# Second attention: the rows' weights spread across partitions by two float16 products in place of one float32 product

**Trace summary.** How to read it: one execution, slowest core, us unless ns; L and a number is a source line. 1 busy time by engine, 2 the same in 40 slices (tenths; PEclk the granted TensorE clock), 3 DMA queues, 4 the chain that set the end, 5 groups by cost and what they waited for, 6 DMA issues and landing times.

```text
span 633.2 us, 11458 instructions
## 1 busy us (share of the span) xinstructions
PE 572.0 (90%) x4367; PEld 370.6 (59%) x4367; DVE 470.1 (74%) x923; ACT 335.3 (53%) x655; POOL 368.6 (58%) x281
## 2 busy tenths in 40 slices
PE   8879999999899999698888998989899898989894
PEld 8426465555555554356645665767576575756673
DVE  4874989888989888987797766858667675767343
ACT  2515565655655655565156665556566555653440
POOL 5034565757566658642567769394766838666320
PEclk9958999999999999989999998989999898998997
DMA  3542513040404040104164542543354253243000
GB/s 115 137 121 58 152 49 91 34 105 19 118 6 123 7 116 1 51 2 147 49 162 98 147 97 62 134 99 103 92 127 113 56 147 85 62 98 94 5 0 16
DMA packets 20376, 52.19 MB, mean 82 GB/s; under 512 B 6167, under 2 KB 10072, under 8 KB 20258
## 3 DMA queue, kind: packets, MB, share of 16 engines
q1 hardware_dynamic: 19696, 50.56, 31.1%
q10 hardware_dynamic: 626, 0.90, 0.5%
HBM read 16.42 MB, written 0.23 MB: 26 GB/s over the span
## 4 chain that ended last, share of the span: by engine, by line
PE 64%; DVE 13%; issue 8%; POOL 7%; SPq 3%; DMA 3%; ACT 2%; POOLq 0%; DVEq 0%
PE banks L1437 10%; PE banks L1185 8%; PE banks L1225 7%; PE banks L1147 7%; PE banks L1423 6%; POOL arena L992 5%; PE banks L1400 4%; PE banks L1169 4%; PE banks L1128 4%; DVE arena L619 4%; PE banks L1131 3%; DVE arena L461 3%; SPq L794 2%; DMA arena<-arena 2%; PE banks L1447 2%
## 5 line engine op out<-in xcount | busy, mean ns | idle before, releaser
L619 DVE SCALAR_TENSOR_TENSOR arena<-banks,arena 128x500 f32<-128x500 f32 x192 | 129.9, 732 | 45.5 <-POOL arena L992 23.5
L461 DVE TENSOR_REDUCE arena<-banks 112x1 f32<-112x500 f32 x192 | 124.1, 674 | 33.0 <-PE banks L1147 32.0
L946 POOL TENSOR_TENSOR arena<-arena 125x896 f32<-125x896 f32 x48 | 100.5, 2093 | 35.7 <-ACT arena L1621 34.5
L992 POOL TENSOR_TENSOR arena<-arena 128x1500 f32<-128x1500 f32 x31 | 95.9, 3093 | 39.5 <-DMA arena<-arena 38.1
L1705 ACT ACTIVATE arena<-banks 125x448 f32<-125x448 f32 (+1 forms) x112 | 57.9, 517 | 104.5 <-PE banks L1423 102.8
L1621 ACT ACTIVATE arena<-banks 125x896 f32<-125x896 f32 x96 | 87.6, 913 | 14.1 <-PE banks L1169 13.1
L1437 PE MATMUL banks<-arena 125*128 125x224 f32 x360 | 92.8, 370 | 0.2 <-issue 0.2
L628 DVE TENSOR_REDUCE arena<-banks 120x2 f32<-120x1500 f32 (+1 forms) x32 | 56.9, 1778 | 32.4 <-PE banks L1400 23.5
L1147 PE MATMUL banks<-arena 96*112 96x500 f16 x192 | 73.2, 414 | 1.2 <-DMA arena<-arena 0.8
L1423 PEld LDWEIGHTS banks<-ident,arena 120*125 120x125 f32 (+1 forms) x416 | 59.9, 190 | 22.5 <-issue 10.5
L1225 PE MATMUL banks<-arena,wk_hi 128*128 128x500 f16 x192 | 58.4, 387 | 16.2 <-DVE arena L619 14.2
(11 more groups left out here) (195 smaller groups left out, 849.5 us busy)
## 6 DMA issues: line engine op xcount, KB each, us to landing
arena<-arena SPq DMA_DIRECT2D x124, 187.5 KB, 3.4
arena<-arena SPq DMA_DIRECT2D x96, 93.8 KB, 2.2
ctx_nat<-in_ctx SPq DMA_DIRECT2D x8, 672.0 KB
ctx_nat<-in_ctx SPq DMA_DIRECT2D x5, 750.0 KB
arena<-in_ctx SPq DMA_DIRECT2D x2, 750.0 KB
ctx_nat<-in_ctx SPq DMA_DIRECT2D x3, 250.0 KB
arena<-arena SPq DMA_DIRECT2D x2, 375.0 KB, 9.5
arena<-in_cos SPq DMA_DIRECT2D x1, 750.0 KB, 4.1
```

Of the source, the lines that this page charges most:

```text
L461: dve.tensor_reduce(max3[0:112, k // 3, k % 3:k % 3 + 1], bank[0:112, 0:NB], AX.X, ALU.max)\
L619: ins = dve.scalar_tensor_tensor(out=to, in0=bank, scalar=kb[:, a:a + 1], in1=table_j[:, cols_j], op0=ALU.add, op1=ALU.mult)
L946: pool.tensor_tensor(psum[0:KP], pt[0][0:KP] if k == 1 else psum[0:KP], pt[c % RING_P][0:KP], ALU.add).then_inc(pooled, 1)
L992: pool.tensor_tensor(kr[b.s][:, a, 0:S], kr[b.s][:, a, 0:S], us[a % 2], ALU.add)\
```

**Old kernel.**

| | before |
|---|---|
| median of three runs | 632.63 us (630.63 to 635.67) |
| profiled execution, its own time | 634.97 us |
| its span | 633.2 us |
| PE busy | 572.0 us (90%) |
| VectorE (DVE) busy | 470.1 us (74%) |
| GpSimd (POOL) busy | 368.6 us (58%) |
| ScalarE (ACT) busy | 335.3 us (53%) |
| mean granted TensorE clock | 0.956 |
| chain that ended last, by engine | PE 64%, DVE 13%, issue 8%, POOL 7% |

**Computes.**

```python
xn = layer_norm(x, gamma_x, beta_x)          # the context, 1500 rows
ln = layer_norm(latents, gamma_l, beta_l)    # the tokens, 56 rows
q = (ln @ Wq)                                # scaled by 64 ** -0.5
k = concat(rope_rotate_k(xn @ Wk), ln @ Wk)  # 1556 keys
v = concat(xn @ Wv, ln @ Wv)
attn = softmax(einsum('bhid,bhjd->bhij', q, k))
out = einsum('bhij,bhjd->bhid', attn, v) @ Wo
```

**Modification.** On GpSimd the reciprocal of the row sum is multiplied by 1024 before it goes into the weight; the four weights of a row are then copied to float16 (`high`), the rest is taken as a second float16 (`low`), and both are laid out on diagonals, in place of the one float32 array: two arrays of 120x448 float16 in the same bytes. On PE two float16 matmuls against float16 ones, accumulated in the same bank, stand in place of the one float32 matmul. ScalarE's copy out of PSUM multiplies by 1/1024. Two constants are set once, ahead of the second attention.

```diff
+        upscale, at = carve(at, (2,))
+        ones_h, at = carve(at, (128,), F16)
+        halves, at = carve(at, (2, 2, 4), F16)
...
-        v, at = carve(at, (4, 2 * Q))
-        wdiag = [nrm_t[:].rearrange("p (a b) -> p a b", a=4), v]
+        v, at = carve(at, (8 * Q,))
+        wdiag = [w.bitcast(F16).rearrange("p (h a b) -> p h a b", h=2, a=4) for w in (nrm_t[:], v)]
...
@@ weigh_c(b, g), GpSimd @@
                 pool.tensor_tensor(whole[0:ROWS], whole[0:ROWS], neg_one[0:ROWS], ALU.pow).then_inc(weight_step, 1)
+                m = 3 * (2 * b.n + g)
                 pool.wait_ge(weight_step, n + 3)
+                pool.tensor_tensor(whole[0:ROWS], whole[0:ROWS], upscale[0:ROWS], ALU.mult).then_inc(split_step, 1)
+                pool.wait_ge(split_step, m + 1)
                 pool.tensor_tensor(weight[0:ROWS, g], away[0:ROWS, g],
                                    whole[0:ROWS].unsqueeze(1).broadcast_to([ROWS, 2, 2]), ALU.mult)\
                     .then_inc(weight_step, 1)
                 pool.wait_ge(weight_step, n + 4)
+                each = weight[0:ROWS, g].rearrange("p a b -> p (a b)")
+                high, low = halves[0:ROWS, g, 0], halves[0:ROWS, g, 1]
+                pool.tensor_copy(high, each).then_inc(split_step, 1)
+                pool.wait_ge(split_step, m + 2)
+                pool.tensor_tensor(low, each, high, ALU.subtract).then_inc(split_step, 1)
+                pool.wait_ge(split_step, m + 3)
...
-                pool.tensor_tensor(wdiag[g][0:ROWS], sel[0:ROWS].unsqueeze(1).broadcast_to([ROWS, 4, 2 * Q]),
-                                   weight[0:ROWS, g].rearrange("p a b -> p (a b)").unsqueeze(2)
-                                   .broadcast_to([ROWS, 4, 2 * Q]), ALU.mult).then_inc(wdiag_done, 1)
+                for k, part in enumerate((high, low)):
+                    pool.tensor_tensor(wdiag[g][0:ROWS, k],
+                                       sel[0:ROWS].unsqueeze(1).broadcast_to([ROWS, 4, 2 * Q]),
+                                       part.unsqueeze(2).broadcast_to([ROWS, 4, 2 * Q]), ALU.mult).then_inc(wdiag_done, 1)
...
+            pool.memset(upscale[:], 1024.0).then_inc(sel_done, 1)
+            pool.memset(ones_h[:], 1.0).then_inc(sel_done, 1)
-            pool.wait_ge(sel_done, 2)
+            pool.wait_ge(sel_done, 4)
...
@@ scale_c, PE @@
-                pe.wait_ge(wdiag_done, 2 * b.n + h + 1)
+                pe.wait_ge(wdiag_done, 2 * (2 * b.n + h + 1))
                 pe.wait_ge(t_free, use)
-                pe.matmul(misc[:, 0:2 * QUAD], ones[0:ROWS, :],
-                          wdiag[h][0:ROWS].rearrange("p a b -> p (a b)"),
-                          start=True, stop=True).then_inc(t_full, 1)
+                for k in range(2):
+                    mm = pe.matmul(misc[:, 0:2 * QUAD], ones_h[0:ROWS, :],
+                                   wdiag[h][0:ROWS, k].rearrange("p a b -> p (a b)"),
+                                   start=(k == 0), stop=(k == 1))
+                mm.then_inc(t_full, 1)
...
@@ scale_c, ScalarE @@
-                act.activation(rb[h], misc[:, 0:2 * QUAD], ACT.Copy).then_inc(t_free, 1)
+                act.activation(rb[h], misc[:, 0:2 * QUAD], ACT.Copy, scale=1.0 / 1024.0).then_inc(t_free, 1)
```

More of the change, by code:

```diff
@@ L323, in build @@
             "below_step", "away_done", "weight_step", "wdiag_done"))
+        split_step = sem("split_step")
         block = ctx.enter_context(nc.Block())
```

**Forecast.** PE was taken to bound the second attention; its product saves 16 times 0.37 us, 5.9 us, cut to 4.5 to 5 us by waits for VectorE, with GpSimd's work absorbed: 628.0 us, within 624.0 to 633.5 us.

**Outcome.** Run time went down by 0.7%.

The changed kernel takes 628.23 us (median of 19 runs, 624.11 to 630.46), the kernel before in the same comparison 632.01 us (19 runs, 630.1 to 635.67). The ratio is 0.993, with a 95% interval of 0.9911 to 0.9949: 4.4 us less by the ratio, 3.1 to 5.6 us by its interval.

The account below looks back on a forecast made before the run.

Parts of the forecast that it names:

- the first term of the sum: PE's changed product on the chain: 0.38 us against 0.75 us, 0.37 us less, 16 times, 5.9 us in all.
- The loss to waits for VectorE: VectorE's rotation, which already holds PE up now and then, was expected to take back some of PE's 5.9 us.
- The forecast of 4.5 to 5 us: Whole kernel: the gain expected from PE's 5.9 us after some is lost to waits for VectorE; 628.0 us predicted.
- GpSimd's extra work is absorbed: Second attention: about 1.8 us more per group, 29 us over the stage, fits idle times of 4.27 and 3.78 us.
- The rival: GpSimd's added 1.8 us lands on the chain once per batch, eight times; 641 us; slower by over 1% had chance 0.08.

**Why the prediction was right, and which of its steps were not.**

**The main cause of the gain: PE's two float16 products take 0.38 us where the float32 product took 0.75 us, 16 times, on the chain that sets the end.** That was the first term of the sum, 5.9 us, and the trace after shows the two durations to 0.01 us (15 of the 16 products stand in the chain before, 14 after). With the whole change but every older buffer at its old place, the kernel took 624.97 us, 7.1 us less than before (interval 5.6 to 8.7 us). With GpSimd's part of that kernel kept and the one float32 product put back on PE, it took 634.29 us. With the second of the two float16 products left out, it took 620.3 us, a further 3.7 us less, where 16 x 0.19 us is 3.0 us. The Trainium skill, "FP8 and Floating Point Precision", section "TensorE Precision Notes", has full float32 as four passes through the array. The trace agrees: 0.75 us is four times the 0.19 us of one float16 product, as if four passes gave way to two.

**The loss to waits for VectorE, put at about 1 us: not there.** From the product close to the end of a batch's second half (LATE) to that of the next first half (EARLY) the kernel before has 17.30 us and the changed one 16.91 us, the whole saving. Across the stretch where PE does wait for VectorE's rotation of the keys, with a fall of the clock in both and the same 2.84 us for the addition, it was 20.03 us before and 19.55 us with the buffers at their old places, again no loss (0.48 us less, where one product saves 0.37 us). One of the two products of a batch runs ahead of that wait, but PE releases gamma, and with it the wait's whole chain, behind this product: gamma starts 1.48 us after the product's start before and 1.10 us after it then. The end of the wait moves up with the product, so the wait does not take the saving up.

**What brought the result down to the forecast was a term that the prediction did not have.** The change carves 74 words out of the arena ahead of the second set of keys. GpSimd's addition of the rotated halves to those keys, 128x1500, then takes 3.38 us in place of 2.84 us, and in four of the eight batches one such addition stands on the chain behind gamma, 4 x 0.54 = 2.2 us, and two more stand on it near the start and the end of the stage, which makes up to 3.2 us. A hole of 74 unused words in the kernel before, with nothing else changed, measured 2.1 us more (ratio 1.0033, 1.0013 to 1.0053). Putting the buffers of the changed kernel back to their old places gave 2.7 us by the ratios. The forecast of 4.5 to 5 us was near the measured 4.4 us by luck: an assumed loss of 1 us to VectorE that did not come stood where 2 to 3 us went to the places of buffers, and the clock gave some of that back. A prediction that reads the diff for buffers that it moves would have asked this; the trace of before already held both durations, 2.84 and 3.37 us, for one instruction of one shape.

**GpSimd's extra work is absorbed: right, except at the start.** The estimate was 1.8 us for each group, absorbed in idle time. In the middle of the stage the idle time ahead of gamma went from 4.27 to 2.18 us, and gamma started when PE let it. In the first batch GpSimd has no idle time ahead of gamma, and the work is on the chain. GpSimd's extra work with the old float32 product cost 1.8 us (ratio 1.0029, 1.0006 to 1.0051), of which its trace shows 0.7 us by the first product. Runs at the same mean granted clock, 0.964, differ by 0.8 us; the rest goes with a lower clock in six of its ten runs. The rival, a cost in every batch, 14 us, is ruled out.

**The sum.** 5.9 us from PE, less 2.2 us by address, less 0.7 us for GpSimd at the start, is 3.0 us (2.5 us with 2.7 us for the places). The ratio gives 4.4 us, with 3.1 us at the lower end of its interval. What is missing fits what the granted clock did, though that part is argued and not isolated. After a stretch in which PE waits for the rotation the granted clock often falls to the lower of its two levels (1.2 in place of 2.4 GHz) for a part of two neighbouring windows of 3 us. The windows of PE (stretch in us, length, PE busy and its instructions, PEclk, DMA share, GB/s), before, show the wait and then the fall:

```profile
417.00:420.00 3.00, 0.95 (x5) 1.00 0.00 0
420.00:423.00 3.00, 2.89 (x12) 0.62 0.10 21
```

In the changed kernel, after the wait of the next batch, there was none:

```profile
453.00:456.00 3.00, 2.30 (x13) 1.00 0.01 3
456.00:459.00 3.00, 3.00 (x28) 1.00 0.61 129
459.00:462.00 3.00, 3.00 (x21) 1.00 0.48 132
```

Two batches of one kernel (the change with the older buffers at their old places) differ by such a fall: 18.50 us without and 20.18 us with, 1.7 us. Windows of 3 us from 330 to 600 us show six falls before and four after. It varies from run to run: the mean granted clock has its median at 0.967 over the 19 runs of the changed kernel and 0.964 over 23 of the kernel before. At 0.967 in both, the changed kernel took 627.57 us (median of 5 runs) and the kernel before 630.57 us (7 runs): 3.0 us, as the sum has it.

The change with the older buffers at their old places also gained more than its sum. There 5.9 less 0.7 us is 5.2 us, and the measured 7.1 us (5.6 to 8.7) is more. Against the kernel with GpSimd's part and the float32 product it gained 9.3 us. In the traces of these two, the eleven distances between products from 356 to 561 us add up to 204.91 us with the float32 product and 197.72 us with the float16 ones, 7.2 us less, where 11 x 0.37 = 4.1 us; in that stretch the first kernel has five falls of the clock and the second three. The five kernels that keep the float32 product show six, six, six, six and five falls in one trace each, the three with float16 products four, three and four. So the falls seem rarer with the shorter product, and that would be a part of the gain which the prediction had no term for. With one trace of each kernel, whether the change makes them rarer or chance does was not isolated. The Trainium skill, "TensorE: Matmul & The Clock Gate", section "What's actually happening", has the clock at half or full rate, and at nothing in between in the kernels measured there. The traces fit that: none of the windows from 330 to 600 us is below 0.50, and 0.62 and 0.82 in neighbouring windows can be mixtures of 0.5 and 1.0.

**What to carry to other kernels.**

Price a matmul on the chain by its neighbours in the chain view, per column and type: that gave the duration of the new products to 0.01 us. Before you take off a loss to a wait, look at what releases it: here that lay behind the product on the same chain, and the saving stayed whole. Read a diff for what it moves as well as for what it computes: a constant carved ahead of a large buffer changes the distance between operands of instructions elsewhere, so put new constants at the end. Where one line of the profile has two durations for one shape, find out which buffers go with which before anything is moved.

**What the runs showed of the hardware.**

GpSimd's float32 addition of 128x1500 in place, arena + arena, takes 2.84 us or 3.37 us by the distance between its two inputs: 2.84 us at 6119 and 6191 words (remainder 3 by 4 words, 16 bytes), 3.37 to 3.39 us at 6193 (remainder 1) and at 9000 and 6000 (remainder 0). Moving both inputs together by 3 words changed nothing. VectorE's rotation, which writes the same buffers, took 0.73 us in every layout. Why the distance matters was not measured.
